# Second cross attention of a four-stage kernel: scores of two heads in row groups, 1024-column exponentials, maxima two pairs ahead, the shift added from PSUM

### What is the reference?

```python
def _L1_xattn_ref(x, y, Wq, bq, Wkv, bkv, Wo, bo):
    b, l, d = x.shape            # 8, 256, 128
    m = y.shape[1]               # 1601 keys, 96 channels
    h, dh = 16, d // 16
    q = (jnp.einsum('bld,ed->ble', x, Wq) + bq).reshape(b, l, h, dh)
    kv = (jnp.einsum('bmc,ec->bme', y, Wkv) + bkv).reshape(b, m, h, 2 * dh)
    k, v = (kv[..., :dh], kv[..., dh:])
    att = jax.nn.softmax(jnp.einsum('blhd,bmhd->blmh', q, k) / jnp.sqrt(dh), axis=2)
    out = jnp.einsum('blmh,bmhd->blhd', att, v).reshape(b, l, d)
    return jnp.einsum('bld,ed->ble', out, Wo) + bo

x = x + jnp.tanh(g_xattn[1]) * _L1_xattn_ref(_layernorm(x, axis=-1), ctx_768, ...)
```

### Which lines change?

The whole body of the stage is rewritten. Keys and queries are no longer double-buffered by batch but by group: those of a group are made two groups ahead, one item at a slot. There are 7 slots in a pair, of two key tiles each. A score is two products that contract 32 rows each, one for each head, into different PSUM banks. Maxima are made two pairs ahead, also for the first batch (two pairs of them before the loop) and the last one. The two heads' maxima go into a wide tile, are transposed into PSUM, and VectorE adds them to the queries in place; the DMAs of the shift are gone. Values go in 5 items instead of 7. There is one PSUM accumulator instead of two, two sets of score banks of 1024 columns instead of three of 512, and the projection fills one bank instead of two.

```diff
+    STEPS = (KT + 1) // 2
+    PROBS = 4
+    SETS = 2
+    ROWS = 2 * QD
+    START = [("q", 0, 0), *(("k", 0, c) for c in range(NC)), *(("max", 0, k) for k in range(MAXIMA)), ("turn", 0, 0),
+             *(("v", 0, j) for j in range(NV)), ("q", 1, 0), *(("k", 1, c) for c in range(NC)),
+             *(("max", 1, k) for k in range(MAXIMA))]
+    def items(p, first, last):
+        g, h = divmod(p, 2)
+        slots = [[] for _ in range(STEPS)]
+        if not (last and p == NP - 1):
+            slots[1].append(("turn", p + 1, 0))
+        if not (first and p == 0):
+            slots[2].append(("project", p - 1, 0))
...
+        if h == 0 and not (last and g >= NG - 2):
+            for u, it in enumerate([("q", g + 2, 0), *(("k", g + 2, c) for c in range(NC))]):
+                slots[u + 1].append(it)
+        if p == NP - 2 and not last:
+            for j in range(NV):
+                slots[j + 2].append(("v", 0, j))
+        if not (last and p >= NP - 2):
+            for k in range(MAXIMA):
+                slots[k * STEPS // MAXIMA].append(("max", p + 2, k))
+        return slots
...
-        banks = m.ps("banks", [P, 2 * RING, 512])
-        scores = banks[:, 0:RING, :]
-        helper = banks[:, RING:2 * RING, :]
-        pacc = m.ps("pacc", [P, 2, 512])
+        scores = m.ps("scores", [P, SETS, 2, 2 * S])
+        helper = m.ps("helper", [P, RING, 512])
+        pacc = m.ps("pacc", [P, 512])
...
-                def put_shift(b):
...
-                        sp.dma_start(q16[row:row + 1, b % 2, column(i, 0):column(i + 1, 0)]
-                                     .rearrange("a (u q) -> a u q", q=P), shift[units, :]).then_inc(shift_in, 16)
...
+                def turn(b, p, f, bank):
+                    pe.wait_ge(mu_ready, b * NP + p + 1)
                     fill(f)
+                    for q in range(TB):
+                        ins = pe.transpose(helper[:, bank, q * P:(q + 1) * P], mu[:, q, :], ident[:, :])
+                    ins.then_inc(filled, 1)
...
+                def score(b, p, u, shifted):
+                    n = b * PER_BATCH + p * STEPS + u
+                    if u == 0:
+                        pe.wait_ge(freed, shifted + 1)
+                    if not (isinstance(n, int) and n < SETS):
+                        pe.wait_ge(exp_done, n - SETS + 1)
+                    r0 = heads_rows(p)
+                    for i, t in enumerate(tiles(u)):
+                        for j in range(2):
+                            r = r0 + j * QD
+                            ins = pe.matmul(scores[0:keys(t), (p + u) % SETS, j, i * S:(i + 1) * S],
+                                            k16[r:r + QD, group(p), t * P:t * P + keys(t)],
+                                            q16[r:r + QD, group(p), :], start=True, stop=True)
+                    ins.then_inc(scores_ready, 1)
...
+                            act.activation(prob[0:rows, (p * STEPS + u) % PROBS, :, 0:w],
+                                           scores[0:rows, (p + u) % SETS, :, 0:w], ACT.Exp,
                                            scale=UNSPLIT).then_inc(exp_done, 1)
...
                 def maximum(p, k, f, bank):
                     w = CHUNK[k % NC][1]
                     dve.wait_ge(filled, f + 1)
+                    dve.tensor_reduce(mx[:, p % 2, k:k + 1], helper[:, bank, 0:w], AX_X, ALU.max).then_inc(freed, 1)
+                    if k == MAXIMA - 1:
+                        c = heads_rows(p) + HROW
+                        dve.wait_ge(freed, f + 1)
+                        dve.tensor_reduce(mu[:, :, c:c + QD + 1:QD].rearrange("a q j -> a j q"),
+                                          mx[:, p % 2, :].rearrange("a (j q c) -> a j q c", q=TB, c=NC), AX_X,
+                                          ALU.max).then_inc(mu_ready, 1)
+
+                def shift_queries(p, f, bank):
+                    r = heads_rows(p)
+                    dve.wait_ge(filled, f + 1)
                     dve.wait_ge(freed, f)
+                    dve.scalar_tensor_tensor(q16[r:r + ROWS, group(p), :], helper[r:r + ROWS, bank, 0:TB * P],
+                                             -1.0 / SPLIT, q16[r:r + ROWS, group(p), :],
+                                             ALU.mult, ALU.add).then_inc(freed, 1)
```

More of the change, by code:

```diff
@@ L1297, in narrow_attention @@
     MAXIMA = 2 * TB * NC
[L1298 to L1310, removed]
+    VT = 3
+    NV = -(-KT // VT)
+    STEPS = (KT + 1) // 2
@@ new lines, in narrow_attention @@
+    PER_BATCH = NP * STEPS
+    PROBS = 4
+    SETS = 2
+    ROWS = 2 * QD
+    HROW = 3 * DH
+    START = [("q", 0, 0), *(("k", 0, c) for c in range(NC)), *(("max", 0, k) for k in range(MAXIMA)), ("turn", 0, 0),
[8 more added lines that the diff above has]
+            slots[2].append(("project", p - 1, 0))
+        if p == 0 and not first:
+            slots[4].append(("turn_out", 0, 0))
+            slots[6].append(("output", 0, 0))
+        if h == 0 and not (last and g >= NG - 2):
[8 more added lines that the diff above has]
+        return slots
@@ new lines, in count, with fill_base, fill_of @@
+    def count(first, last):
+        return sum(len(s) for p in range(NP) for s in items(p, first, last))
+    MIDDLE = count(False, False)
+    AHEAD_FILLS = len(START) + count(True, False) - MIDDLE
+    assert len(START) % RING == 0 and count(True, False) % RING == 0 and MIDDLE % RING == 0
+    def fill_base(b, first):
+        return len(START) if first else AHEAD_FILLS + MIDDLE * b
+    def fill_of(p, it, first):
+        k = 0
+        for pp in range(NP):
+            for s in items(pp, first, False):
+                for i in s:
+                    if pp == p and i == it:
+                        return k
+                    k += 1
+        raise ValueError(it)
@@ L1311, in narrow_attention, with tiles, over @@
+    def tiles(u):
+        return range(2 * u, min(2 * u + 2, KT))
+    def over(eng, batch):
+        batch(0, True, False)
+        with eng.Fori(1, NB - 1) as b:
+            batch(b, False, False)
+        batch(NB - 1, False, True)
     with ExitStack() as ctx:
@@ L1358, in narrow_attention, with heads_rows, group, target @@
         attnT_ready = m.sem("attnT_ready")
[L1360 to L1389, removed]
+        def heads_rows(p):
+            return ROWS * (p % 2)
+        def group(p):
+            return p // 2 % NG
+        def target(b, g):
+            return (b, g) if g < NG else (b + 1, g - NG)
+        def queries_made(b, g):
+            nb, s = target(b, g)
+            return NG * nb + s
         with nc.Block() as block:
@@ L1420, in _ @@
             @block.gpsimd
             def _(pool):
[L1423 to L1436, removed]
@@ L1438, in _, with batch @@
-                over_batches(pool, batch)
+                pool.memset(mu[:, :, :], 0.0).then_inc(cleared, 1)
+                pool.memset(vall[:, KT - 1, :], 0.0).then_inc(cleared, 1)
+                pool.memset(vst[:, :, :, :, :], 0.0).then_inc(cleared, 1)
+                pool.tensor_tensor(x[:, :, :], x[:, :, :], bias[:, None, :].to_broadcast([P, NT, D]),
+                                   ALU.add).then_inc(x_biased, 1)
+                pool.wait_ge(cleared, 3)
+                def batch(b, first, last):
+                    for p in range(NP):
+                        if p == 0:
+                            pool.wait_ge(v_ready, NV * (b + 1))
+                        if not (first and p < 2):
+                            pool.wait_ge(pv_done, b * PER_BATCH + (p - 1) * STEPS)
+                        pool.tensor_copy(vst[:, p % 2, :, :, 0:VD],
+                                         vall[:, :, 2 * p * VD:2 * (p + 1) * VD]
+                                         .rearrange("k t (j v) -> k t j v", j=2)).then_inc(v_staged, 1)
@@ L1440, in _, with fill, make_queries @@
+                for b in range(NB):
+                    batch(b, b == 0, b == NB - 1)
             @block.tensor
             def _(pe):
[L1442 to L1446, removed]
+                def fill(f):
+                    if not (isinstance(f, int) and f < RING):
                         pe.wait_ge(freed, f - RING + 1)
-                def prepare(nb, j, f, bank):
+                def make_queries(b, g, f, bank):
+                    nb, s = target(b, g)
@@ L1452, in prepare @@
                     fill(f)
[L1453 to L1466, removed]
+                    pe.matmul(helper[:, bank, 0:S], wq[:, s, :], xnT[:, bass.ds(nb * S, S)],
+                              start=True, stop=True).then_inc(filled, 1)
@@ new lines, in make_keys, with make_values @@
+                def make_keys(b, g, c, f, bank):
+                    nb, s = target(b, g)
+                    c0, w = KCHUNK[c]
+                    if c == 0:
+                        pe.wait_ge(ctxT_in, 16 * nb + 16)
+                    fill(f)
+                    pe.matmul(helper[:, bank, 0:w], wk[:, s, :], ctxT[:, c0:c0 + w],
+                              start=True, stop=True).then_inc(filled, 1)
```

(176 more changed lines are left out.)

285 lines of the change are left out of this document (50 added, 235 removed).

### Where does the old version spend its time?

How to read it: one execution, slowest core, us unless ns; L and a number is a source line. 1 busy time by engine, 2 the same in 40 slices (tenths; PEclk the granted TensorE clock), 3 DMA queues, 4 the chain that set the end, 5 groups by cost and what they waited for, 6 DMA issues and landing times. The chain is left out here.

```text
span 3771.2 us, 66286 instructions
## 1 busy us (share of the span) xinstructions
PE 3341.1 (89%) x18672; PEld 1767.7 (47%) x18672; DVE 2679.6 (71%) x5744; ACT 2000.7 (53%) x3435; POOL 335.8 (9%) x351
## 2 busy tenths in 40 slices
PE   3899999999999999979888885599889988969999
PEld 2254545454545455556666662133333333325665
DVE  4788888888878886577777756577777877634444
ACT  1276767676767678833333321166556655663222
POOL 1201010101010100011111110000000000023000
PEclk7699999999999999978788876699999999989999
DMA  3000000000000000000000000200000000000000
GB/s 108 15 1 14 1 14 1 15 1 14 1 15 1 8 1 1 0 1 1 0 0 0 0 0 13 87 8 7 8 3 6 7 9 1 1 1 1 1 0 11
DMA packets 7734, 35.09 MB, mean 9 GB/s; under 512 B 2651, under 2 KB 3016, under 8 KB 6329
## 3 DMA queue, kind: packets, MB, share of 16 engines
q1 hardware_dynamic: 7546, 32.82, 2.5%
HBM read 31.63 MB, written 1.05 MB: 9 GB/s over the span
## 5 line engine op out<-in xcount | busy, mean ns | idle before, releaser
L576 ACT ACTIVATE wa_prob<-wa_banks,wa_lift 128x512 f32<-128x512 f32 (+1 forms) x832 | 574.3, 690 | 306.0 <-DVE wa_prob_lo L650 209.1
L650 DVE TENSOR_TENSOR wa_prob_lo<-wa_prob,wa_prob_hi 128x512 f16<-128x512 f32 (+1 forms) x832 | 615.1, 740 | 111.7 <-ACT wa_prob_hi L576 108.6
L1628 ACT ACTIVATE na_prob<-na_banks 128x512 f32<-128x512 f32 (+1 forms) x832 | 467.1, 597 | 289.2 <-PE na_banks L1487 283.5
L576 ACT ACTIVATE wa_prob_hi<-wa_banks,wa_lift 128x512 f16<-128x512 f32 (+1 forms) x832 | 572.4, 688 | 0.0
L611 DVE TENSOR_REDUCE wa_mx<-wa_banks 128x401 f32 (+1 forms) x896 | 489.5, 570 | 93.8 <-PE wa_banks L439 93.8
L1706 DVE TENSOR_REDUCE na_mx<-na_banks 128x401 f32 (+1 forms) x896 | 467.0, 569 | 109.7 <-PE na_banks L1473 88.3
L517 PE MATMUL wa_pacc<-wa_prob_lo,wa_rows_hi 128*97 128x512 f16 (+1 forms) x832 | 325.0, 391 | 41.4 <-DVE wa_prob_lo L650 37.9
L1487 PE MATMUL na_banks<-na_q,na_k 128*128 (+3 forms) x832 | 318.1, 393 | 32.5 <-DMA na_q<-na_shift 27.8
L457 PE MATMUL wa_banks<-wa_q_hi,wa_ctx_hi 97*128 (+3 forms) x832 | 320.4, 385 | 11.4 <-DMA wa_q_hi<-wa_shift 6.6
L512 PE MATMUL wa_pacc<-wa_prob_hi,wa_rows_hi 128*97 128x512 f16 (+1 forms) x832 | 319.5, 384 | 0.1
L458 PE MATMUL wa_banks<-wa_q_lo,wa_ctx_hi 96*128 (+3 forms) x832 | 319.1, 384 | 0.0
(11 more groups left out here) (246 smaller groups left out, 5035.7 us busy)
## 6 DMA issues: line engine op xcount, KB each, us to landing
wa_ctx_rows<-ctx_rows SPq DMA_DIRECT2D x8, 630.5 KB, 4.2
wa_ctxT<-ctxT SPq DMA_DIRECT2D x8, 606.6 KB
na_ctxT<-ctxT SPq DMA_DIRECT2D x8, 606.6 KB
ew_e_w<-e_w SPq DMA_DIRECT2D x1, 4608.0 KB
ew_e_w<-e_w SPq DMA_DIRECT2D x1, 2304.0 KB
all_x<-x SPq DMA_DIRECT2D x1, 1024.0 KB, 5.8
rw_r_wq<-r_wq SPq DMA_DIRECT2D x1, 1024.0 KB
rw_r_wk<-r_wk SPq DMA_DIRECT2D x1, 1024.0 KB
```

The lines of the kernel that those rows point to most:

```text
L576: ins = act.activation(out, scores[0:keys(t), score_slot(t, par), :], ACT.Exp, scale=UNSPLIT, bias=lift[0:keys(t), :])
L650: dve.tensor_tensor(prob_lo[ks, prob_slot(t), :], prob[ks, prob_slot(t, WRING), :], prob_hi[ks, prob_slot(t), :], ALU.subtract).then_inc(l ...
L1628: act.activation(prob[0:keys(t), prob_slot(t), :], scores[0:keys(t), score_slot(t, par), :], ACT.Exp, scale=UNSPLIT).then_inc(exp_done, 1)
```

### How long did it take before?

| | before |
|---|---|
| median of the runs | 3769.56 us |
| the profiled execution's span | 3771.2 us |
| TensorE busy | 3341.1 us (89%) |
| VectorE busy | 2679.6 us (71%) |
| ScalarE busy | 2000.7 us (53%) |
| GpSimd busy | 335.8 us (9%) |
| first key product and last exponential of the changed stage | 2299.5 and 3356.5 us |

### Did it help?

Change in run time: +8.6%.

The changed kernel takes 4098.87 us (median of 4 runs, 4094.57 to 4104.85) against 3770.53 us before: a ratio of 1.0862, 95% interval 1.083 to 1.0894. It is 328 us slower.

The account below looks back on a forecast made before the run. VectorE was taken to set the loop's pace: seven batches of 107 us and a last of 90 make 839, 124 less than 963; with 62 us from the earlier start, 186 us off, so 3585 us, range 3540 to 3660.

Parts of the forecast that it names:

- The step that failed: Changed stage's loop: two heads' score products side by side halve TensorE's score columns, so VectorE sets the pace, 10.1 us a pair.
- The strongest way to end slower: Changed stage: less busy TensorE drops to the lower clock, a pair takes some 15.8 us, kernel near 3950 us; chance slower 0.04.
- its 7.8 us of columns: TensorE in a pair of the changed stage: roughly 7.8 us of columns stay, costing twice that at the lower clock.
- The stage's start: Before the loop: 32 single reductions (18 us) and two groups' preparation; first exponential at 2331 instead of 2393, 62 us earlier.
- The loop: Changed stage, 8 batches: seven of 107 us and a last one of 90 make 839 us instead of 963, 124 less.
- the sum: VectorE's work in a middle batch: pairs 81 us, key splits and queries with stalls 20, values and output 6; 107 us.
- the plain pairs: VectorE per pair in the new loop: 9.1 us of maxima and an estimated 1.0 of other work and waits, 10.1 us.
- The stall at a key item: VectorE in the loop: about 0.5 us of stall at each of 16 key splits and the queries, within 20 us a batch.
- the forecast range: Whole kernel's time: 3540 to 3660 us around the predicted 3585 us.

### Why was the prediction wrong?

**The outcome.** Forecast were 3585 us, measured 4099. The main cause is TensorE's clock. The change cuts the contraction of scores and maxima in the second cross attention from 128 rows of the array to 32. With this the granted clock of the stage falls from 0.94 to 0.50, that is to the 1.2 GHz level, and a pair of heads without preparation takes 16.4 us instead of 11.1. When the products of the changed kernel were given all 128 rows again, with queries that are zero outside the head's rows, the clock was 0.92 and the time 3799.6 us, against 4128.6 us (one execution) for the same layout with 32 rows: 329 us, where the change had lost 328. With 65 rows in place of 128 and nothing else altered in columns or order, the clock was 0.52 and the time 4219 to 4309 us. (That run leaves out terms of half the heads, but the clock was 0.50 in the pairs that kept all of theirs too.) The zero rows add nothing to the result, so in this stage the clock went with the rows that the products address and not with useful work. It is no plain count of rows, though: with the 64 rows of two heads as a group it was 0.67 and the time 4016 us. Why the chip grants the clock this way stays open.

**The step that failed** reads: TensorE's score columns halve if the two heads' products run side by side, so VectorE should set the pace. The first half is right: at the lower clock four score products of 32 rows ended 0.61 us after the first one's start, where four of 65 rows, one after the other, took 1.06. The second half took each column at the price of the full clock. VectorE had 9.15 us of work in a pair of 16.40, and TensorE, without a gap, set the pace.

**The strongest way to end slower** was named: the clock drops to the lower level, a pair takes 15.8 us, the kernel 3950. It was given 4 chances in 100, and this is nearly what happened, with 16.4 us. The reason given was wrong: TensorE less busy. It was busy for 97% of 1200 us at clock 0.50. What had not been asked is whether the rows of the products change what clock is granted; the chance was judged by busy time alone. The pair was sized nearly right (twice its 7.8 us of columns is 15.6 us, not 15.8), the kernel's time too low, as the pairs with key preparation, which took 24.65 us, were not priced at the lower clock. The Trainium skill, page "TensorE: Matmul & The Clock Gate", section "What's actually happening", says that the ratio is set "based on how busy the PE has been recently". If busy means the busy time of the trace, the stage would have stayed at the upper level by that, and the trace disagrees, with 97% busy at 0.50. Its section "Why this matters for your kernels" advises to slice small contractions into row groups so that they run at the same time; the trace agrees on the overlap (0.61 us instead of 1.06), and the runs show that the clock can cost more than it gives.

**The stage's start** was right: the first exponential was expected at 2331 us on the trace's clock instead of 2393, and came at 2333.6. Making two pairs' maxima ahead of the loop instead of eight gives 60 us.

**The loop** was forecast at 839 us for 8 batches with VectorE setting the pace, and took 1345.5. With 128 rows in scores and maxima and the clock at 0.92 it still took 1045.5, against 963.1 before. There a middle batch took 136.3 us instead of the 107 of the sum, and seven such batches are the whole miss of 206 us. Of the 29 us about 8 are the plain pairs, put at 10.1 us each and measured at 11.1, as before the change. The rest is in the pairs with preparation. The stall at a key item was put at 0.5 us and was 1.5 on average, because product, copy and split stand in one slot and VectorE works in order: 16 us of a batch. A wait of TensorE of 5.4 us for the next batch's context was not in the sum. The layout of the queries per head, which is not part of the change, added about 30 us to the kernel, or 4 a batch.

What the changed kernel would take at the full clock throughout no run shows. With 32 rows in the scores and 128 in the maxima a plain pair took 10.6 us at clock 1.00, TensorE being busy for all of it, so VectorE did not set the pace there either. An estimate: 3799.6 less 30 for the layout (its cost at the lower clock) is 3770 us, the time of the kernel before, and with all 64 pairs at the forecast 10.1 us instead of 11.1 it is about 3705, still above the forecast range. So the fall of the clock is the main cause but not the only step that was too cheap: the preparation takes back what the earlier start gives.

**A smaller cost of row groups** was not in the sum: in the kernel before, with only its maxima cut to 32 rows, each change between a score of 128 rows and a maximum of 32 took 0.10 us more, at full clock, and a pair 12.85 us instead of 11.08. That kernel took 3884.8 us against 3776.0. Between a maximum and the products that weigh the values nothing was added (0.27 us against 0.26). The Trainium skill, page "TensorEngine Tiling (Array Packing)", section "Key Properties", says that a change of the tiling mode drains TensorE. The trace does not show a drain as such, but 0.10 us more from start to start fits it. How much of the 16.4 us in the changed kernel is such changes was not isolated.

### What carries over to other kernels?

Before you cut a contraction into row groups to save columns, ask what the rest of the stage does for TensorE's clock: at the lower level the products that you didn't touch cost more too. One and the same pair of heads took 10.5 us at clock 1.00 and 19.0 us at 0.50. Here padding with zero rows, which looks like waste, was 329 us faster than leaving them out. And where a stage alternates between products of 128 and of 32 rows, such as scores and maxima here, count about 0.10 us for a change; a price per column read at one clock level holds only if the change leaves alone what the level was granted for.

### What did the runs show of the hardware that was not expected?

- In stretches in which TensorE is busy for 86 to 97% of the time, the granted clock followed the rows that two kinds of products contract: 0.92 with 128 rows in scores and maxima, 0.80 with 128 in the maxima and 32 in the scores, 0.67 with 64 in both, 0.52 with 65 in both, 0.51 with 32 in both. The values are means of stretches at the two levels: the same pair of heads with 64 rows took 10.5 us at 1.00 and 19.0 us at 0.50.
- It isn't a plain count of rows: 64 rows, where products of different groups may overlap, had a higher clock than 65, where none can. Whether the overlap is the reason was not settled.
- In the kernel before, 16 maxima of 32 rows in each pair left the plain pairs at clock 1.00, beside scores of 128 rows and 512 columns.
- A change between scores of 128 rows and maxima of 32 adds 0.10 us at full clock, in both directions. Beside the products of 128 rows and 32 columns that weigh the values it adds nothing (0.27 us against 0.26).
